# Linear attention with keys projected channels first, a block shuffle, and a new order of every engine

## The edit

Keys are projected channels first (128 channels x 256 rows) and get bias and gelu in one ScalarE operation out of PSUM, whose accumulator also gives their sum; before, they were projected rows first together with the values, VectorE added the bias, and a matmul with ones gave the sum. TensorE then turns the keys to rows first, and VectorE's two rotation products read them from PSUM. VectorE's bias operation is left with the values alone. The pairs of the blocks are swapped by a VectorE shuffle instead of a TensorE matmul and a ScalarE copy; the sign goes into the sine table of the queries. The residual's turn is an operation of its own on TensorE, the queries' two products are two pieces on GpSimd, and all four loops have a new order.

```diff
@@ -511,17 +510,23 @@
                 pool.wait_ge(s["rstd"], i + 1)
                 pool.tensor_tensor(shift[:, u, :], nm[:, u, :], rstd[:, u, :], ALU.mult).then_inc(s["shift"], 1)
 
-            def turn_q(i):
+            def cos_q(i):
                 u = i % U
                 pool.wait_ge(s["qs"], i + 1)
                 pool.tensor_tensor(qc[:, u, :], q[:, u, :], g["cosF"][:, :], ALU.mult).then_inc(s["qc"], 1)
+
+            def sin_q(i):
+                u = i % U
+                pool.wait_ge(s["qs"], i + 1)
                 pool.tensor_tensor(qs[:, u, :], q[:, u, :], g["sinF"][:, :], ALU.mult).then_inc(s["qsn"], 1)
 
             for i in range(K + 3):
                 if 0 <= i - 3 < K:
                     root(i - 3)
                 if 0 <= i - 1 < K:
-                    turn_q(i - 1)
+                    cos_q(i - 1)
+                if i < K:
+                    sin_q(i)
 
         @block.vector
         def _(v):
@@ -540,28 +545,36 @@
                     last = v.bn_aggr(mv[:, u, t, :], st[:, u, t, :])
                 last.then_inc(s["mv"], 1)
 
-            def take_kv(i):
+            def take_v(i):
                 u = i % U
-                bias = g["bkv"][:, layer(i), :].unsqueeze(1).broadcast_to([P, NT, 2 * C])
-                v.wait_ge(s["pkv"], i + 1)
-                v.tensor_tensor(kv[:, u], A[u].rearrange("p (h c) -> p h c", h=NT), bias, ALU.add).then_inc(s["kv"], 1)
+                bias = g["bv"][:, layer(i), :].unsqueeze(1).broadcast_to([P, NT, C])
+                v.wait_ge(s["pv"], i + 1)
+                v.wait_ge(s["q"], i + 1)
+                v.tensor_tensor(vals[:, u], D[u][:, N:2 * N].rearrange("p (h c) -> p h c", h=NT), bias, ALU.add)\
+                 .then_inc(s["v"], 1)
 
             def inverse(i):
                 u = i % U
                 v.wait_ge(s["dens"], i + 1)
                 v.reciprocal(z[:, u, :], z[:, u, :]).then_inc(s["z"], 1)
 
-            def turn_k(i):
+            def cos_k(i):
                 u = i % U
-                v.wait_ge(s["k"], i + 1)
-                v.scalar_tensor_tensor(out=kc[:, u], in0=k[:, u], scalar=GELU_SHIFT, in1=g["cosT"][:, :, :],
-                                       op0=ALU.add, op1=ALU.mult)
-                pairs = [t.rearrange("p h (c t) -> p (h c) t", t=2) for t in (ks[:, u], k[:, u], g["sinT"][:, :, :])]
-                v.scalar_tensor_tensor(out=pairs[0], in0=pairs[1][:, :, ::-1], scalar=GELU_SHIFT, in1=pairs[2],
-                                       op0=ALU.add, op1=ALU.mult).then_inc(s["ks"], 1)
+                v.wait_ge(s["kt"], i + 1)
+                v.scalar_tensor_tensor(out=kc[:, u], in0=A[u][:, 0:N].rearrange("p (h c) -> p h c", h=NT),
+                                       scalar=GELU_SHIFT, in1=g["cosT"][:, :, :], op0=ALU.add,
+                                       op1=ALU.mult).then_inc(s["kc"], 1)
+
+            def sin_k(i):
+                u = i % U
+                v.wait_ge(s["kt"], i + 1)
+                pairs = [t.rearrange("p h (c t) -> p (h c) t", t=2) for t in (ks[:, u], g["sinT"][:, :, :])]
+                v.scalar_tensor_tensor(out=pairs[0], in0=A[u][:, 0:N].rearrange("p (k t) -> p k t", t=2)[:, :, ::-1],
+                                       scalar=GELU_SHIFT, in1=pairs[1], op0=ALU.add, op1=ALU.mult).then_inc(s["ks"], 1)
 
             def join_k(i):
                 u = i % U
+                v.wait_ge(s["kc"], i + 1)
                 v.wait_ge(s["ks"], i + 1)
                 v.tensor_tensor(kc[:, u], kc[:, u], ks[:, u], ALU.add).then_inc(s["kcs"], 1)
 
@@ -571,78 +584,101 @@
                 v.scalar_tensor_tensor(out=kvbd[:, u, :], in0=A[u][:, 0:C], scalar=1.0 / N, in1=g["head_mask"][:, :],
                                        op0=ALU.mult, op1=ALU.mult).then_inc(s["kvbd"], 1)
 
+            def swap_blocks(i):
+                u = i % U
+                v.wait_ge(s["kvbd"], i + 1)
+                v.stream_shuffle(kv2[:, u, :], kvbd[:, u, :], SWAP).then_inc(s["kv2"], 1)
+
             def scaled(i):
                 u = i % U
                 v.wait_ge(s["out"], i + 1)
                 v.wait_ge(s["z"], i + 1)
                 v.tensor_tensor(y[:, u].rearrange("p h (n d) -> p (h n) d", d=HD),
-                                A[u][:, 0:N].rearrange("p (n d) -> p n d", d=HD),
+                                A[u][:, N:2 * N].rearrange("p (n d) -> p n d", d=HD),
                                 spread(z[:, u, :], HD), ALU.mult).then_inc(s["yz"], 1)
+
+            def residual(i):
+                u = i % U
                 v.wait_ge(s["yz"], i + 1)
+                v.wait_ge(s["ht"], i + 1)
                 yu = y[:, u].rearrange("p h c -> p (h c)")
                 v.tensor_tensor(yu, D[u][:, 0:N], yu, ALU.add).then_inc(s["y"], 1)
 
-            for i in range(K + 3):
-                if 0 <= i - 3 < K:
-                    stats(i - 3)
-                if 0 <= i - 3 < K:
-                    aggr(i - 3)
-                if 0 <= i - 0 < K:
-                    take_kv(i - 0)
+            for i in range(K + 2):
                 if 0 <= i - 2 < K:
                     inverse(i - 2)
-                if 0 <= i - 0 < K:
-                    turn_k(i - 0)
+                if 0 <= i - 1 < K:
+                    cos_k(i - 1)
+                if 0 <= i - 2 < K:
+                    scaled(i - 2)
+                if 0 <= i - 1 < K:
+                    join_k(i - 1)
+                if 0 <= i - 2 < K:
+                    residual(i - 2)
+                if 0 <= i - 2 < K:
+                    stats(i - 2)
+                if 0 <= i - 2 < K:
+                    aggr(i - 2)
                 if 0 <= i - 1 < K:
                     blocks(i - 1)
-                if 0 <= i - 0 < K:
-                    join_k(i - 0)
-                if 0 <= i - 2 < K:
-                    scaled(i - 2)
+                if 0 <= i - 1 < K:
+                    swap_blocks(i - 1)
+                if i < K:
+                    take_v(i)
+                if i < K:
+                    sin_k(i)
 
         @block.tensor
         def _(pe):
-            pe.wait_ge(s["zero"], 4)
-
-            def project(i):
+            def project_k(i):
+                u, l = i % U, layer(i)
+                finished(pe, s["h"], i - U)
+                pe.matmul(A[u][:, 0:N], lhsT=g["Wkv"][:, l, 0:C], rhs=source(i), start=True, stop=True)\
+                  .then_inc(s["pk"], 1)
+
+            def project_q(i):
+                u, l = i % U, layer(i)
+                finished(pe, s["h"], i - U)
+                pe.matmul(D[u][:, 0:N], lhsT=g["Wq"][:, l, :], rhs=source(i), start=True, stop=True).then_inc(s["pq"], 1)
+
+            def project_v(i):
                 u, l = i % U, layer(i)
                 finished(pe, s["h"], i - U)
                 for t in range(NT):
-                    last = pe.matmul(A[u][:, t * 2 * C:(t + 1) * 2 * C], lhsT=source(i)[:, t * P:(t + 1) * P],
-                                     rhs=g["Wkv"][:, l, :], start=True, stop=True)
-                last.then_inc(s["pkv"], 1)
-                pe.matmul(D[u][:, 0:N], lhsT=g["Wq"][:, l, :], rhs=source(i), start=True, stop=True).then_inc(s["pq"], 1)
-
-            def sum_k(i):
+                    last = pe.matmul(D[u][:, N + t * C:N + (t + 1) * C], lhsT=source(i)[:, t * P:(t + 1) * P],
+                                     rhs=g["Wkv"][:, l, C:2 * C], start=True, stop=True)
+                last.then_inc(s["pv"], 1)
+
+            def turn_k(i):
                 u = i % U
                 pe.wait_ge(s["k"], i + 1)
-                pe.wait_ge(s["q"], i + 1)
                 for t in range(NT):
-                    pe.matmul(D[u][:, N:N + 1], lhsT=k[:, u, t, :], rhs=ones[:, :], start=(t == 0), stop=(t == NT - 1))
+                    last = turn(nc, A[u][:, t * P:(t + 1) * P], k[:, u, t * P:(t + 1) * P], ident[:, :])
+                last.then_inc(s["kt"], 1)
+
+            def turn_rows(i):
+                u = i % U
+                pe.wait_ge(s["v"], i + 1)
                 for t in range(NT):
                     last = turn(nc, D[u][:, t * P:(t + 1) * P], source(i)[:, t * P:(t + 1) * P], ident[:, :])
-                last.then_inc(s["ksum"], 1)
+                last.then_inc(s["ht"], 1)
 
             def keys_values(i):
                 u = i % U
                 pe.wait_ge(s["kcs"], i + 1)
+                pe.wait_ge(s["v"], i + 1)
                 for t in range(NT):
-                    last = pe.matmul(A[u][:, 0:C], lhsT=kc[:, u, t, :], rhs=kv[:, u, t, C:2 * C],
+                    last = pe.matmul(A[u][:, 0:C], lhsT=kc[:, u, t, :], rhs=vals[:, u, t, :],
                                      start=(t == 0), stop=(t == NT - 1))
                 last.then_inc(s["kvm"], 1)
-
-            def turn_blocks(i):
-                u = i % U
-                pe.wait_ge(s["kvbd"], i + 1)
-                pe.matmul(A[u][:, C:2 * C], lhsT=g["pair_turn"][:, :], rhs=kvbd[:, u, :], start=True, stop=True)\
-                  .then_inc(s["kv2"], 1)
 
```

(100 more changed lines are left out.)

## What the kernel has to compute

```python
def rope(x):
    ...
    freqs = jnp.repeat(freqs, 2, axis=-1)
    cos, sin = (jnp.cos(freqs), jnp.sin(freqs))
    xp = x.reshape(b, n, half, 2)
    xr = jnp.stack([-xp[..., 1], xp[..., 0]], axis=-1).reshape(b, n, c)
    return x * cos + xr * sin

def linear_attention(x, Wq, bq, Wk, bk, Wv, bv, g, bb):
    b, n, c = x.shape
    hd = c // NH
    q = gelu(x @ Wq + bq) + 0.21
    k = gelu(x @ Wk + bk) + 0.21
    v = x @ Wv + bv
    q_r = rope(q)
    k_r = rope(k)
    to_h = lambda t: t.reshape(b, n, NH, hd).transpose(0, 2, 1, 3)
    q, k, v, q_r, k_r = map(to_h, (q, k, v, q_r, k_r))
    kmean = jnp.mean(k, axis=2, keepdims=True)
    z = 1.0 / (jnp.einsum('bhnd,bhmd->bhnm', q, kmean) + 1e-06)
    kv = jnp.einsum('bhnd,bhne->bhde', k_r, v) / n
    out = jnp.einsum('bhnd,bhde->bhne', q_r, kv) * z
    out = out.transpose(0, 2, 1, 3).reshape(b, n, c)
    return layernorm(out + x, g, bb)
...
for i in range(Wq.shape[0]):
    h = linear_attention(h, Wq[i], bq[i], Wk[i], bk[i], Wv[i], bv[i], lnA_g[i], lnA_b[i])
```

## Where the time went without the edit

| what | before |
| --- | --- |
| span of the profiled execution | 2058.5 us |
| first to last start of the addition of bias to keys and values (L547), 64 units | 118.3 to 425.3 us |
| clock granted to TensorE, 117 to 437 us | 0.99 of full speed |
| VectorE: rotation of keys, cosine (L557), sine (L560), their sum (L566), mean | 530, 666, 587 ns |
| VectorE: 128x256 with one operand in PSUM, division (L578), residual (L583), mean | 411, 424 ns |
| VectorE: 128x512 bias (L547), 128x128 mask of the blocks (L571), mean | 691, 280 ns |
| TensorE: sum of keys (L621) in one step, 307.86 to 308.36 us | 0.50 us |
| TensorE: swap of the blocks' pairs (L637) in one step, 310.60 to 310.99 us | 0.39 us |
| TensorE: turn of two 128x128 tiles (L83), 308.23 to 308.64 us | 0.41 us |
| GpSimd: root, from L506 to the end of L512, 302.36 to 303.70 us | 1.34 us |
| ScalarE: copy of the swapped blocks (L727), mean | 272 ns |
| ScalarE: idle until GpSimd's shift arrives, ahead of L706, sum over the phase | 21.0 us |

### One profiled run, no edit

How to read it: one execution, slowest core, us unless ns; L and a number is a source line. 1 busy time by engine, 2 the same in 40 slices (tenths; PEclk the granted TensorE clock), 3 DMA queues, 4 the chain that set the end, 5 groups by cost and what they waited for, 6 DMA issues and landing times. The chain is left out here.

```text
span 2058.5 us, 46086 instructions
## 1 busy us (share of the span) xinstructions
PE 1714.7 (83%) x14912; PEld 1193.0 (58%) x14912; DVE 1350.0 (66%) x4112; ACT 1229.4 (60%) x2906; POOL 1113.5 (54%) x1932
## 2 busy tenths in 40 slices
PE   4989999978796888779699988799778887879984
PEld 2668888867343444344355555599733444448984
DVE  3468888845673655467677786365578778756554
ACT  2346666654463777746366655678535666567863
POOL 3146656543354556436666658555366665443574
PEclk9989999999797999989799999899858899899998
DMA  6664000000002000000000000145200000013544
GB/s 144 106 178 115 1 1 1 1 1 1 1 1 52 1 2 2 1 1 1 1 2 2 2 3 33 52 132 142 74 9 17 9 9 4 15 41 87 133 115 125
DMA packets 110966, 83.25 MB, mean 40 GB/s; under 512 B 16701, under 2 KB 101806, under 8 KB 110607
## 3 DMA queue, kind: packets, MB, share of 16 engines
q1 hardware_dynamic: 102316, 63.05, 12.6%
q0 software_dynamic: 8416, 17.29, 2.7%
HBM read 51.78 MB, written 31.12 MB: 40 GB/s over the span
## 5 line engine op out<-in xcount | busy, mean ns | idle before, releaser
L2163 ACT ACTIVATE a2prob<-PS 128x512 f32<-128x512 f32 x256 | 143.9, 597 | 96.6 <-PE PS L1892 96.6
L1638 DVE TENSOR_REDUCE a2mx<-PS 128x4 f32<-128x1024 f32 x128 | 155.7, 1218 | 35.7 <-PE PS L1868 34.7
L2163 ACT ACTIVATE a1prob<-PS 128x384 f32<-128x384 f32 x256 | 116.4, 490 | 77.6 <-PE PS L1892 76.6
L1638 DVE TENSOR_REDUCE a1mx<-PS 128x6 f32<-128x768 f32 x128 | 121.9, 953 | 50.2 <-PE PS L1875 48.0
L2166 ACT ACTIVATE a0prob<-PS 128x1024 f32<-128x1024 f32 x128 | 130.0, 1024 | 29.4 <-PE PS L1892 24.2
L1456 POOL TENSOR_SCALAR_AFFINE_SELECT a1prob<-a1prob 128x256 f32<-128x256 f32 x256 | 98.0, 412 | 70.8 <-ACT a1prob L2163 69.8
L2871 PE MATMUL PS<-k_W2e,m1bhid 128*128 x624 | 85.6, 281 | 13.2 <-DVE m1byo L2759 13.1
L83 PE MATMUL PS<-identb,parts 128*128 128x128 bf16 x1024 | 80.7, 227 | 15.5 <-DVE parts L1653 7.9
L2715 POOL DMA_INDIRECT gy<-rows_out,pos x64 | 61.1, 954 | 57.4 <-issue 16.2
L2860 PE MATMUL PS<-m1bxT,m1bw 128*128 128x128 f32 x624 | 87.5, 285 | 4.9 <-ACT m1bxT L2903 3.9
L2860 PE MATMUL PS<-m1axT,m1aw 128*128 128x128 f32 x624 | 85.8, 282 | 4.5 <-ACT m1axT L2903 3.9
(11 more groups left out here) (536 smaller groups left out, 5343.5 us busy)
## 6 DMA issues: line engine op xcount, KB each, us to landing
cv_im<-turned SPq DMA_DIRECT2D x48, 129.0 KB, 4.4
m1awr<-expert_rows SPq DMA_DIRECT2D x77, 66.0 KB
m1bwr<-expert_rows SPq DMA_DIRECT2D x77, 66.0 KB
rows_in<-la_blank SPq DMA_DIRECT2D x78, 64.0 KB, 1.6
rows_out<-m1ayo SPq DMA_DIRECT2D x38, 128.0 KB
m1axin<-rows_in SPq DMA_DIRECT2D x35, 128.0 KB
rows_marked<-in_blank_rows SPq DMA_DIRECT2D x39, 65.0 KB, 2.3
m1bxin<-rows_marked SPq DMA_DIRECT2D x19, 130.0 KB
```

The lines of the kernel that those rows point to most:

```text
L1638: v.tensor_reduce(mx[:, 2 * j:2 * j + 2, :], bank[:, :, 0:SEG * seg_len].rearrange("p h (s n) -> p h s n", n=seg_len), AX.X, ALU.max).then ...
L2163: act.activation(prob[:, h % RING, 0:n_prob], SB[(b * NH + h) % NSB][:, 0:n_prob], ACT.Exp, scale=scale).then_inc(s["exp"], 1)
```

## Forecast, written ahead of the run

A one-step loop through normalization, gelu and shift of q, sine product and root was to bind: 4.05 us plus some 0.3 for handovers, about 4.35; 64 x (4.87 - 4.35) = 33 us, about 32 saved; 2025 us, 2008 to 2043.

## On the chip

The edit saved 2.9% of the run time.

The changed kernel took 1997.88 us, the median of 4 runs (1992.25 to 2002.7), beside 2056.67 us for the kernel before, now the median of 4 runs too: a ratio of 0.9712, 95% interval 0.9687 to 0.9736. The profiled span fell from 2058.5 to 2000.2 us. All of that is in the linear phase: the matmuls on the gelu's output in the block behind it (L861 before, L902 after) first load weights at 389.2 us instead of 450.8, 61.6 us earlier, and everything behind them takes 1611.0 us instead of 1607.7.

What follows compares the result with a forecast made beforehand.

Steps and rivals of the forecast that it cites:

- the loop that the prediction expected to bind: Linear phase: normalization, gelu and shift of q, sine product, root, next normalization within one step; about 4.35 us a unit.
- the 907 ns of the kernel before: Linear phase, GpSimd: the sine product's term in the loop expected to bind, 0.907 us.
- 0.3 us for handovers: Linear phase: some 0.3 us for five handovers, added to 4.05 us of operations in the loop expected to bind.
- about 4.15 us a unit: Linear phase, TensorE: 4.52 us busy, less key sum 0.50 and swap 0.39, plus turn 0.41 and split projection about 0.1.
- about 3.9 us a unit: Linear phase, VectorE: 4.26 us busy, with about 0.27 of bias saved, cheaper key products, and a shuffle of about 0.28 added.
- The two key products: Linear phase, VectorE: reading PSUM, they should cost 0.42 us each instead of 0.53 and 0.67.
- the shuffle: Linear phase, VectorE: adds about 0.28 us, an estimate from the cost of the 128x128 mask.
- The reason given, one operand in PSUM: Linear phase, VectorE: the key products read PSUM and should cost 0.42 us each, as the residual does.
- The strongest way to the other side: Linear phase: GpSimd's products stretch, gelu of q awaits the values' projection; 5.1 us a unit, 2072 us; slower given 0.06.

## Review

### Why the prediction was wrong

The prediction had the direction, the place and the kind of cause, a loop of waits over several engines: 2025 us, 2008 to 2043, faster. The kernel took 1997.88 us, under the range. Below, the step is the mean time from one unit's gelu of q to the next unit's; a loop is a chain of operations and waits that leads from one step back to its own start in the next, or the next but one, and the step cannot be shorter than what the longest of them takes per step.

- **The main cause of the measured outcome** is the linear phase's step, which fell from 4.87 to 3.96 us; 63 of them make 57 of the profile's 58.3 us. With the new operations in the old order of all engines the step was 4.68 us and the kernel 0.73% faster; with the new order it is 3.96 us and 2.88%. So about a quarter of the gain came with the operations, and three quarters only with the order; the new order with the old operations was not run. In the old order, with the new operations in it, the trace shows one tight chain over two steps: statistics, root, normalization, turn back, scale of the rows, projections, gelu of q, the values' bias and the rest of VectorE's work up to the next but one statistics, 9.45 us. By the diff, VectorE's loop now takes a unit's statistics a step earlier, two steps ahead of the projection that needs them and not one.
- **The step that failed** is the loop that the prediction expected to bind, at "about 4.35 us a unit": normalization, gelu and shift of q, sine product and root. It exists, but takes 3.8 us. With half of the values' matmuls left out it ran without slack at a step of 3.79; with GpSimd's cosine product put into it, 0.69 us more, the step grew by only 0.50. The terms that were too large: the sine product, taken at the 907 ns of the kernel before and measured at 726, and 0.3 us for handovers, which net out to nothing, since an engine's next operation starts up to 0.1 us ahead of the recorded end of the last (two normalizations of 0.88 us together, the gelu of q 0.79 us behind their start).
- **TensorE was put too high as well**, at about 4.15 us a unit, and a step of 3.96 shows that it needs no more than that. With the loop alone put right, the prediction would have gone by these 4.15 us, to about 2011 us (an estimate, 64 x 0.72 us saved). The term was worked out from busy time, which does not show what TensorE needs: with the sine product moved behind the root it counted as busy in 80.00 of 80 us at a step of 4.14, and in the changed kernel in 79.85 at 3.96, with the same work.
- **The loop that binds was not in the prediction as one.** It is: key projection, query projection, values, value projection on TensorE; gelu of q, which the program makes wait for the value projection, though it reads only the query projection's part of their common bank; shift of q and scale of the rows on ScalarE; the next key projection. It takes 4.0 us. Taking 0.44 us out of its TensorE part (half of the values' matmuls) lowered the step by 0.17 us, until the loop over the root was in the way. Putting the residual's turn, 0.25 us, ahead of the value projection, with no more work for any engine, raised the step by 0.22, and the kernel to 2014.16 us. That rules out a TensorE that is simply full.
- **VectorE and the operations beside GpSimd.** VectorE was forecast at about 3.9 us a unit; from 71.43 us busy in 80, a 4.0 us step has 3.57. The two key products came to 362 and 415 ns, where 0.42 each was forecast, the shuffle to 296 where 280 was. The reason given, one operand in PSUM, is borne out in the old order: there the new key products ran beside GpSimd's products and took 363 and 411 ns, GpSimd's 727 and 730, where the kernel before, with both operands in SBUF, has 530 and 666, and 820 and 907. In the new order it matters less: with the keys read from SBUF the products took 378 and 415 ns, GpSimd's cosine product 838 instead of 728, and the kernel 1995.87 us, no change. What was left out: the sum of the two products, with both operands in SBUF, also fell, from 587 to 425 ns, as it now runs while GpSimd stands still; in the old order with the new operations, where it starts about as GpSimd's sine product ends, it took 445. With the sine product moved beside it, it took 872 ns. The Trainium skill (SBUF — State Buffer, Who interferes with whom) says that a VectorE instruction with two SBUF inputs contends with a GpSimd instruction that reads SBUF, and that one with at most one SBUF input, outside the 2-port modes, does not. The 872 against 425 ns agree, and so do the key products in the old order.
- **The strongest way to the other side**, a loop of 5.1 us and 2072 us, joined two conditions: GpSimd's products stretch beside VectorE, and the gelu of q also waits for the value projection. The gelu of q did wait for it, and that wait closes the loop that now binds, at 4.0 us and not at 5.1. GpSimd's products did not stretch: 722 to 732 ns in all 64 units.

### What to carry to other kernels

In a software pipeline over several engines, list every loop that closes within one step or two, with the waits that only keep two engines out of one PSUM bank among its edges, and sum it from start to start; the longest sets the step, and an engine that looks full need not. Test it by moving a small piece into the loop without adding work: if the step grows by the piece, that loop binds. Durations of the kernel before that were stretched by a neighbour are not the durations after a new order: start from the shortest ones that the trace shows. GpSimd's sine product took 731 to 921 ns in the kernel before and 726 in the mean in the changed one.

### What the runs showed of the hardware that was not expected

The sum of the keys' products on VectorE and GpSimd's sine product did not share the loss. With GpSimd's order changed so that the sine product starts 0.11 us ahead of the sum, the sum took 872 ns in the mean instead of 425, and the sine product 731 instead of 726. In one such step the sum ended 0.28 us behind the sine product, less than its 0.42 us alone, so that by these records it was not held up for the whole of the other. With VectorE's key products reading both operands from SBUF it was mostly GpSimd that paid: in 30 of 64 units the cosine products of both engines started within 0.03 us of each other, GpSimd's took 0.95 to 0.97 us instead of 0.73, and VectorE's its 0.36. In one unit GpSimd's started 0.17 us ahead, and VectorE's took 0.84 us.

The gelu that also sums the keys leaves a second instruction of 193 ns on ScalarE, reading the accumulator, beside its 473 ns.
